# Third attention's norm inside the combine before it, and a feed-forward's last upward products in thirds

**Trace summary.** The page is one execution under the profiler, slowest core; times in us unless marked ns, Lnnn a source line. Parts: engine busy times, 40 slices in busy tenths (PEclk is TensorE's granted clock), DMA queues, the critical chain, the costliest instruction groups (busy, mean ns, idle before and its releaser), DMA issues. The chain is left out here.

```text
span 3283.9 us, 60250 instructions
## 1 busy us (share of the span) xinstructions
PE 2876.8 (88%) x21018; PEld 2569.8 (78%) x21018; DVE 2219.4 (68%) x5794; ACT 1495.7 (46%) x3235; POOL 1555.7 (47%) x1511
## 2 busy tenths in 40 slices
PE   8979999999999898895798987659997868977798
PEld 6869999999999787794587876647776756966697
DVE  6667777777777677665735667558886765664655
ACT  3246566666565523344524334435544434433442
POOL 2345555656565305634600446458884456450044
PEclk9989999999999899897799987869998878988899
DMA  4022122221212300363004333810001462560533
GB/s 150 1 69 72 55 71 56 57 67 55 69 56 71 121 1 20 97 225 100 20 0 176 98 118 106 244 35 2 2 2 56 169 159 77 183 208 2 205 99 105
DMA packets 147763, 285.78 MB, mean 87 GB/s; under 512 B 20673, under 2 KB 70209, under 8 KB 144385
## 3 DMA queue, kind: packets, MB, share of 16 engines
q1 hardware_dynamic: 113602, 211.57, 19.6%
q0 software_dynamic: 21216, 57.96, 6.7%
q10 hardware_dynamic: 12672, 12.58, 1.1%
HBM read 191.59 MB, written 90.45 MB: 86 GB/s over the span
## 5 line engine op out<-in xcount | busy, mean ns | idle before, releaser
L1669 POOL DMA_INDIRECT MXG<-dxn,IDX x250 | 237.1, 948 | 213.8 <-PE bank L1235 167.6
L1679 POOL DMA_INDIRECT YG<-dyo,POSI x192 | 187.6, 977 | 188.3 <-DMA dyo<-YS 112.9
L2589 POOL TENSOR_SCALAR SX<-SX,MN 128x256 f32<-128x256 f32 x256 | 233.8, 931 | 55.7 <-DVE MN L2513 55.7
L1520 POOL TENSOR_TENSOR SHL<-SGS,SHH 128x512 fp32r<-128x512 f32 x36 | 48.9, 1358 | 435.1 <-ACT SHH L1327 432.9
L1054 POOL TENSOR_TENSOR HL<-HID,HH 128x512 fp32r<-128x512 f32 x56 | 72.5, 1294 | 256.0 <-ACT HH L1021 255.5
L2513 DVE CUSTOM_DVE_ANT_0 SX<-bank,FMASK 128x128 f32<-128x128 f32 (+1 forms) x512 | 155.9, 350 | 50.2 <-PE bank L2403 50.0
L1363 ACT ACTIVATE GH<-bank 128x256 fp32r<-128x256 f32 x250 | 95.9, 384 | 174.9 <-PE bank L1235 173.6
L535 PE MATMUL bank<-MWH,GH 128*128 x500 | 173.0, 346 | 0.0
L535 PE MATMUL bank<-MWH,SHH 128*128 128x256 f32 x352 | 110.7, 314 | 57.9 <-POOL SHL L1520 24.3
L535 PE MATMUL bank<-XTH,WH 128*128 128x512 f32 (+1 forms) x384 | 154.4, 402 | 4.0 <-DVE HF L1065 2.3
L537 PE MATMUL bank<-MWH,GL 128*128 x500 | 157.4, 315 | 0.0
(11 more groups left out here) (459 smaller groups left out, 11474.9 us busy)
## 6 DMA issues: line engine op xcount, KB each, us to landing
dyo<-YS SPq DMA_DIRECT2D x250, 128.0 KB
RAW<-in_wheads SPq DMA_DIRECT2D x68, 320.0 KB, 5.9
BB<-dgates SPq DMA_DIRECT2D x68, 256.0 KB, 3.6
GB<-dgates SPq DMA_DIRECT2D x68, 256.0 KB, 4.3
RAW<-in_eL SPq DMA_DIRECT2D x32, 304.0 KB, 3.0
dkeptL<-MWL SPq DMA_DIRECT2D x32, 304.0 KB
dkeptL<-MWH SPq DMA_DIRECT2D x32, 304.0 KB
MWH<-dkeptL SPq DMA_DIRECT2D x8, 1216.0 KB, 13.4
```

The lines of the kernel that those rows point to most:

```text
L1669: nc.gpsimd.indirect_dma_start(MXG[:, n % XGS, :], None, dxn, bass.IndirectOffsetOnAxis(ap=IDX[:, b:b + 1], axis=0)).then_inc(x_in[n % XGS ...
L1679: nc.gpsimd.indirect_dma_start(YG[:, i % YGS, :], None, dyo[0:m.blocks * P, :], bass.IndirectOffsetOnAxis(ap=POSI[:, c * NT + t:c * NT + t ...
L2589: nc.gpsimd.tensor_scalar(part, part, MN[:, n % RING2, 1:2], None, ALU.subtract).then_inc(s_less1, 1)
```

**Timings so far.**

| what | us |
|---|---|
| median of 3 runs | 3284.03 (3283.84 to 3290.91) |
| profiled execution: its time, its span | 3285.58, 3283.9 |
| first feed-forward, from one expert's additions to the next, with an upward product between | 4.18 |
| one upward product of 12 matmuls in L3's late steps on TensorE | 2.75 |
| one downward product of 12 matmuls there | 1.53 |
| L3: last addition to x ends, third attention may start | 2936.7 |
| TensorE's busy share, 2890 to 2900, 2930 to 2940, 2940 to 2950 | 100%, 17%, 56% |
| granted clock of TensorE in these | 1.00, 0.79, 0.50 |

**Reference program.**

```python
x = x + 0.5 * _L0_ffn_ref(_layernorm(x), ...)    # twice: ahead of and behind the first attention
...
x = x + 0.5 * _L3_ffn_ref(_layernorm(x), ...)    # 8 experts, 2 of them per row, and a shared part 704 wide
x = x + _L3_attn_ref(_layernorm(x), ...)         # linear attention with gates
x = x + 0.5 * _L3_ffn_ref(_layernorm(x), ...)    # the same weights again

def _L0_ffn_ref(x, ...):                         # 7 routed experts, 1 shared
    shared_sum = jax.vmap(_ffn, in_axes=(None, 0, 0))(flat_x, shared_w1, shared_w2).sum(0)
    ...                                          # the rows that each expert keeps, and their weights w
    routed_sum = jnp.zeros_like(flat_x).at[sel_idx].add(jax.vmap(_ffn)(inp, routed_w1, routed_w2) * w[:, :, None])

def _L3_attn_ref(x, Wq, Wk, Wog, Wig, g_weight):
    q = silu(x @ Wq.T) * SCALE;  k_sig = sigmoid(x @ Wk.T);  gf = log_sigmoid(-k_sig)
    o = _gla(q, k_sig, x, gf)                    # x itself is the value
    go = o @ Wog.T + x @ Wig.T
    return rms(o) * g_weight * go * sigmoid(go)
```

**Change tried.** The third attention becomes "tailed" like the others. Its norm group g runs in the loop of the mixture ahead of it, at the slot k of the group's last tile (4, 7, 9, 14): moments and root at k, scaling at k + 1, transposes and parts at k + 2. Its normed rows go to OS, which lies where that mixture's low weights were, so the scaling waits until these are stored in memory; SyncE stores the low parts of all kept weights and waits for them before it stores the high ones. In the first feed-forward one more upward product stands ahead of the loop, and the last eight are cut in thirds of four matmuls, one third in each of the loop's first 24 turns.

```diff
@@ -97,9 +97,10 @@
 
         return max(0, (w + 1) * self.J - self.early)
 
-    def front_of(self, g):
-
-        return max(self.slot_of(GROUP * g + GROUP - 1), self.late + g)
+    def front_of(self, g, nx=None):
+
+        ready = self.slot_of(GROUP * g + GROUP - 1)
+        return ready if nx and nx.kind == 'attn3' else max(ready, self.late + g)
 
     def slot_of(self, t):
 
@@ -388,8 +389,8 @@
         QB = r.put('QB', [P, NGC, B, GC])
         ATA = r.put('ATA', [P, TRI // GC, B, GC])
         AT = r.put('AT', [P, 2, TRI])
+        OS = r.put('OS', [P, NT, D])
         XG = r.put('XG', [P, NT, D])
-        OS = r.put('OS', [P, NT, D])
         GTH = r.put('GTH', [P, 2, KC, S], F32R)
         GTL = r.put('GTL', [P, 2, KC, S], F32R)
         SQS = r.put('SQS', [P, 2, 2])
@@ -463,11 +464,11 @@
         gg_gate, os_done = sem('gg_gate'), sem('os_done')
 
 
-        stages, kept, kept_all, loads, others, fills = [], {}, 0, 0, 0, 0
+        stages, kept, kept_all, low_kept, loads, others, fills = [], {}, 0, 0, 0, 0, 0
         pieces = steps = ln = tr = l0 = moe = rt = added = blocks = xd = gates = 0
         for s in STAGES:
             kind, _, name = s.partition(':')
-            tailed = len(stages) and stages[-1].kind == 'moe' and kind in ('moe', 'attn1', 'attn2')
+            tailed = len(stages) and stages[-1].kind == 'moe' and kind in ('moe', 'attn1', 'attn2', 'attn3')
             st = Stage(kind, name, (pieces, steps, ln, tr, l0, moe, rt, added, blocks, xd, gates), tailed)
             if tailed:
                 stages[-1].next = st
@@ -548,10 +552,10 @@
             return range(GROUP * g, GROUP * (g + 1)), slice(GROUP * g, GROUP * (g + 1))
 
         def rows_of(st, t):
-            return XNR[:, t % GROUP, :] if st.tailed else XN[:, t, :]
+            return OS[:, t, :] if st.kind == 'attn3' else XNR[:, t % GROUP, :] if st.tailed else XN[:, t, :]
 
         def banks_of(st):
-            return TURN_BANKS if st.routed else RING
+            return TURN_BANKS if st.routed else (4, 5) if st.kind == 'attn3' else RING
 
         def tables_vector(dve):
             dve.wait_ge(ld_c, 112)
@@ -612,7 +616,9 @@
 
         def front_norm(act, st, g):
             act.wait_ge(ln_rs, GROUPS * st.ln + g + 1)
-            if st.tailed and g:
+            if st.kind == 'attn3':
+                act.wait_ge(w_kept, 16 * st.low_kept)
+            elif st.tailed and g:
                 act.wait_ge(turned, st.tr * HALF + 2 * g)
                 if st.kind == 'moe':
                     act.wait_ge(xn_out, 16 * (GROUPS * st.moe + g))
@@ -948,9 +955,17 @@
 
         SEARCH = len(SHIFTS)
         PAIR_BANKS = (6, 4)
+        PARTS = 3
+        UPS_AHEAD = EARLY_UPS + 4
+        assert NW + EXPERTS - 1 < UPS_AHEAD + (EXPERTS - 3) // PARTS
 
         def expert_of(x):
             return x // L0_E, 1 + x % L0_E
+
+        def spread(i):
+
+            s = UPS_AHEAD + i // PARTS
+            return (s, i % PARTS) if s < NW + EXPERTS else (0, 0)
 
         def l0_tensor(pe, st):
             front_tensor(pe, st)
@@ -960,6 +975,20 @@
                 if s >= 2:
                     pe.wait_ge(h_done, st.steps + s - 1)
                 up_tensor(pe, st, j, s % 2, w * W).then_inc(up_done, 1)
+
+            def up_part(s, part):
+
+                w, j = expert_of(s - NW)
+                if part == 0:
+                    piece_there(pe, st, j)
+                    pe.wait_ge(h_done, st.steps + s - 1)
+                for n in range(4 * part, 4 * part + 4):
+                    m, k, c = n // 6, n // 3 % 2, n % 3
+                    col = j * st.f.cols + (m * KC + k) * P
+                    last = nc.tensor.matmul(bank[2 * m + s % 2][:, :], (WL if c == 2 else WH)[:, col:col + P],
+                                            (XTL if c == 1 else XTH)[:, k, w * W:(w + 1) * W], start=n % 6 == 0, stop=n % 6 == 5)
+                if part == PARTS - 1:
+                    last.then_inc(up_done, 1)
 
             def shared_out(w):
                 pe.wait_ge(h_ready, st.steps + w + 1)
@@ -995,9 +1024,11 @@
             up(EARLY_UPS + 1)
             ranks0_tensor(pe, st)
             up(EARLY_UPS + 2)
+            up(EARLY_UPS + 3)
             for i in range(EXPERTS):
-                if EARLY_UPS + 3 + i < NW + EXPERTS:
-                    up(EARLY_UPS + 3 + i)
+                s, part = spread(i)
+                if s:
+                    up_part(s, part)
                 down(i)
 
         def l0_scalar(act, st):
@@ -1038,11 +1069,13 @@
             high(0)
             high(1)
             silu(EARLY_UPS + 2)
+            silu(EARLY_UPS + 3)
             for i in range(EXPERTS):
                 if i + 2 < EXPERTS:
                     high(i + 2)
-                if EARLY_UPS + 3 + i < NW + EXPERTS:
-                    silu(EARLY_UPS + 3 + i)
+                s, part = spread(i)
+                if s and part == PARTS - 1:
+                    silu(s)
 
         def l0_pool(pool, st):
 
@@ -1112,12 +1145,14 @@
             product(EARLY_UPS)
             keep0_weights(dve, st, product)
             product(EARLY_UPS + 2)
+            product(EARLY_UPS + 3)
             dve.wait_ge(shared_done, NW * (st.l0 + 1))
             dve.wait_ge(l0_made, 6 * (st.l0 + 1))
             for i in range(EXPERTS):
                 added(i)
-                if EARLY_UPS + 3 + i < NW + EXPERTS:
-                    product(EARLY_UPS + 3 + i)
+                s, part = spread(i)
+                if s and part == PARTS - 1:
+                    product(s)
 
         FILLS = 8
         LOGIT, COUNT = 4, 5
@@ -1288,9 +1323,9 @@
                     down(b - 3 * LAGS, cols[b - 3 * LAGS])
 
             nx = st.next
-            for k in range(m.front_of(GROUPS - 1) + (5 if nx else 1)):
+            for k in range(m.front_of(GROUPS - 1, nx) + (5 if nx else 1)):
                 for g in range(GROUPS if nx else 0):
-                    done = m.front_of(g)
+                    done = m.front_of(g, nx)
                     if k == done + 2:
                         front_turn(pe, nx, 2 * g)
                         front_turn(pe, nx, 2 * g + 1)
@@ -1387,11 +1422,11 @@
             if not m.gated:
                 nc.scalar.sem_inc(b_act, m.blocks)
             nx = st.next
-            for k in range(m.front_of(GROUPS - 1) + (4 if nx else 1)):
+            for k in range(m.front_of(GROUPS - 1, nx) + (4 if nx else 1)):
                 if k < m.late:
                     shared_scalar(act, st, m.early + k)
                 for g in range(GROUPS if nx else 0):
-                    done = m.front_of(g)
+                    done = m.front_of(g, nx)
                     if k == done + 2:
                         front_high(act, nx, 2 * g)
                         front_high(act, nx, 2 * g + 1)
@@ -1614,12 +1649,12 @@
                     keep(b - 3 * LAGS)
 
             nx = st.next
-            for k in range(m.front_of(GROUPS - 1) + (3 if nx else 1)):
+            for k in range(m.front_of(GROUPS - 1, nx) + (3 if nx else 1)):
                 tiles = [t for t in range(NT) if k == m.slot_of(t)]
                 if k < m.late:
                     shared_product(dve, st, m.early + k)
                 for g in range(GROUPS if nx else 0):
-                    done = m.front_of(g)
+                    done = m.front_of(g, nx)
                     if k == done + 1:
                         front_deviations(dve, nx, g)
                     if k == done + 2:
@@ -1703,6 +1738,7 @@
             if st.keeps:
                 for j in range(m.blocks // 2, m.pieces):
                     keep_piece(sp, st, 1, j)
+                sp.wait_ge(w_kept, 16 * (st.kept + m.pieces))
                 for j in range(m.pieces):
                     keep_piece(sp, st, 0, j)
 
...
```

More of the change, by code:

```diff
@@ L129, in __init__ @@
         self.keeps, self.cached = False, False
-        self.kept, self.loads, self.others, self.fills = 0, 0, 0, 0
+        self.kept, self.low_kept, self.loads, self.others, self.fills = 0, 0, 0, 0, 0
         (self.pieces, self.steps, self.ln, self.tr, self.l0, self.moe, self.rt, self.added, self.blocks, self.xd, self.gates) = before
@@ L479, in build @@
                 kept[name] = kept_all
+            st.low_kept = low_kept
+            if st.keeps:
+                low_kept = st.kept + (st.f.J if st.f else st.m.pieces)
             if st.cached:
@@ L632, in front_turn @@
                 pe.wait_ge(xt_lo, st.tr * HALF + p - len(banks) + 1)
-            turn_pair(bank[banks[p % len(banks)]], XNR if st.tailed else XN, p, GROUP if st.tailed else NT)
+            ring = st.tailed and st.kind != 'attn3'
+            turn_pair(bank[banks[p % len(banks)]], XNR if ring else OS if st.tailed else XN, p, GROUP if ring else NT)
         def front_high(act, st, p):
@@ L1637, in moe_vector @@
                 for g in range(GROUPS if nx else 0):
-                    if k == m.front_of(g):
+                    if k == m.front_of(g, nx):
                         front_moments(dve, nx, g)
```

(2 more changed lines are left out.)

**Estimate beforehand.** First feed-forward paced by TensorE, then VectorE's additions; third attention's norm delays a nearly always busy TensorE, later products paced by GpSimd. 3284.0 - 8.8 + 11 = 3286 us, range 3270 to 3298.

**Effect.** The kernel needs nearly the same time, 0.24% more.

| | us |
|---|---|
| before, median of 23 runs beside the change | 3285.49 (3277.66 to 3296.71) |
| with the change, median of 23 runs | 3294.50 (3286.28 to 3303.20) |
| ratio | 1.0024, interval 1.0016 to 1.0031 |
| span of the profiled execution, before and after | 3283.9 and 3291.6 |

The change makes the kernel 0.24% slower (the medians stand 9.0 us apart). Two stretches moved, one each way. A single trace scatters besides: L3's combine before the third attention starts 14.4 us earlier than before in the trace of the change, of which the first feed-forwards explain 9.4, and 10.1 to 14.7 us earlier in the traces of the experiments. So the traces are used for the lengths of stretches, and the repeated runs for the whole.

What follows compares the result with a forecast made beforehand.

Steps and rivals of the forecast that it cites:

- what the early norm loses on balance: Third attention: last whole row about 23 us later, 12 us gained from there to the first products' end, net 11 us lost.
- The thirds in the first feed-forward: First feed-forward, two executions: 71.1 us become 66.6 us with 24 steps of 2.37 us; gain 4.4 us each, 8.8 in all.
- The order of waits in the combine: Combine's shared steps: root waits about 5 us for moments, next Silu about 2.5 us late, then norm, then TensorE's transposes wait.
- The price of the combine: Combine before third attention: three groups at 7 to 8 us each, so the last whole row comes about 23 us later.
- The gain behind the combine: Last row to first products' end: 32 us becomes about 17 us, paced by GpSimd's six weight pieces, plus 3; 12 gained.
- The table loads: ScalarE in the combine: a load of 1.28 us before each root and one more before the next Silu.
- The ordered stores: Stores of weights, ordered, end well before the last combine and cost nothing.
- The way to the other side: Groups' waits hide in TensorE's queue, only transposes (1 us each) add to the tail: 9 us gained, 3266 us; faster: 0.22.

**Why the prediction held: two opposite terms, one of them too small.**

The change made the kernel 0.24% slower (3294.5 against 3285.5 us, medians of 23 runs each); the forecast was 3286 us, no clear difference, within a range, 3270 to 3298 us, that holds the measured time. That range is three times as wide as the measured loss, and the forecast expected a loss of 2 us, where 9.0 were measured: its chain of causes was right in the main, but what the early norm loses on balance was put at 11 us and measured 19.3. The main cause of the loss is that TensorE waits, inside L3's late steps, for rows that ScalarE has not scaled yet. With the change it stood still three times ahead of a group's transposes, 13.7 us in all, where it had waited for nothing but 1.7 us before. With nothing changed but the place of these transposes (and of the high and low parts made of them), one slot later, the kernel took 3277.8 us instead of 3294.5, each beside its own runs of before (ratios 0.9981 and 1.0024).

**The thirds in the first feed-forward: right in sum, by two errors that cancel.** The step was that a loop of nine turns bound by TensorE (4.18 us) and nineteen bound by VectorE (1.76 us) becomes 24 turns of 2.37 us, 4.4 us gained per execution. The turns measured 2.35 us (three in 7.06), and each execution gained 4.7 us. But the loop before took 69.2 us, not the 71.1 of the sum (after the ninth long turn the next additions followed in 2.30 us, not 4.18), so that the loop gained 5.8 us where 7.2 were booked; and the product moved ahead of it cost 1.1 us where 2.7 were booked. That the two cancel is luck. With this part alone the kernel took 3273.1 us against 3282.6, ratio 0.9969 (0.9955 to 0.9984), 10 us for a forecast of 8.8.

**The order of waits in the combine: right, and its lengths for the first group only.** Moments, then root, then the next Silu late, then the scaling, then transposes at the head of TensorE's queue: the trace shows just this chain. In the first group the root came 5.35 us after its step's Silu had started (forecast 5), and the next Silu 6.87 us behind that Silu, where these steps are 4.18 us apart: 2.7 us late (forecast 2.5). In the second and third group the root came 7.3 and 8.1 us after, and the next Silu 4.7 and 5.4 us late. The forecast took each group by itself, but VectorE's queue chains them: in the third group's step the second group's high and low parts (k + 2 = 9) stand ahead of the third group's moments, the low parts alone from 2923.31 to 2924.60.

**The price of the combine: too small, 23 us for a measured 29.0.** This is the term that was too small, by 6.0 of the 8.3 us that the early norm lost beyond the forecast; the other 2.3 are those of the gain behind the combine. Waits and transposes of the three groups cost 6.1, 5.4 and 7.4 us (forecast 5.7 each), together 18.9 against 17.1: the third group's wait was 5.7 us alone. The waits for hidden lows and for the sums rose from 1.7 to 6.5 us, 4.8 us (forecast 3 to 4.5). And the forecast priced everything at the full clock: in the wait the granted clock fell from 1.00 to 0.50 (2.4 to 1.2 GHz), and the three upward products behind the transposes took 4.40, 3.52 and 4.62 us instead of 2.75, 4.3 us that no term had. 18.9 + 4.8 + 4.3 = 28.0 of the 29.0 us. The transposes themselves took some 1.75 us per group where eight of them took 1.04 at the full clock, so the lower clock is in all some 6.4 of the 29.0 us. The Trainium skill, "TensorE: Matmul & The Clock Gate", section "What's actually happening", describes these two clock levels and that an idle spell brings the lower one; the trace agrees (0.50 behind the wait of 4.3 us, 512-column matmuls 0.43 us apart there, 0.23 us at 1.00). With TensorE kept busy by idle matmuls in the waits, the first group's clock stayed at 1.00 and gained 1.9 us; in the others little was gained, since the idle matmuls outlasted the wait or the clock fell all the same, and the combine was still 73.0 us long. What the clock costs in all three groups is thus worked out from rows, not shown by a run.

**The gain behind the combine: right in kind, 9.7 us for a forecast 12.** The forecast took the raw weights' load from the trace of before (5.6 us) and GpSimd's six pieces as the pace. They did set the pace; but GpSimd started 6.5 us after the last addition instead of 5.6, was done with its last piece at 2969.4, 18.1 us after the last addition, and the products ended 4.3 us behind that, where 17 and 3 us had been booked.

**The table loads: a real part, a small one.** The forecast named two loads of 1.28 us per group. With a copy in place of the root for three groups, which needs no table, the combine shrank by 2.9 us of the 29.0; in the first group only the load behind the root delayed anything. The Trainium skill, "ScalarE: Activation LUTs", section "What ACT_TABLE_LOAD costs", gives about 2.66 us for a switch, load and drain together. The trace of this change doesn't show a second part: from the load's start to the start of the Silu behind it were 1.30 us (2888.64 to 2889.94).

**The ordered stores: as forecast, no cost seen.** They are in the kernel with the norm behind the late steps as well: its waits in the late steps are those of before, and its combine is longer than before by 6.6 us, which VectorE's work for the norm fills (2.5 and 4.2 us). Alone they were not tried.

**The way to the other side** was that the waits hide in TensorE's queue and only the transposes count, 3266 us. They did not hide. The kernel with the transposes a slot later is the nearest to it, and took 3277.8 us: it still lost 13.2 us in the combine (where TensorE waited 7.6 us for hidden lows, for 1.7 us of waits in all before) and gained 10.3 behind it, so that its gain of 0.19% is the feed-forward's 0.31% less what the attention's part still lost.

Was the early norm ever worth it? In none of the forms tried. With the norm behind the late steps the sum of combine and first products was 81.7 us, with the transposes a slot later 81.4, and 78.5 before. A reason shown is that VectorE, which the norm needs, works for the combine too: the norm's moments and lows stand ahead of additions in its queue (combine 53.0 instead of 46.4 us even with TensorE's waits in its late steps as before).

**What to carry to other kernels.**

Work that is put into the steps of a busy engine must have its data ready when that engine reaches it; count how many queues the data passes between the step that makes it ready and the place where it is consumed, look at what other groups put into these queues in the same step, and try one slot more than looks enough: here one slot was worth 16 us. Spreading a large product over many turns pays where the turns alternate between two engines as the limit: price it by the two kinds of turn. And when two parts of a change are forecast with opposite signs, measure each alone, since the small sum says nothing of either.

**What the runs showed of the hardware.**

Behind three waits of TensorE of 3.7, 4.3 and 5.7 us the granted clock stood at 0.50 instead of 1.00, and it rose again some 3 to 5.5 us after the matmuls had started again. A wait of 2.4 us (before 2905.81) left it at 1.00, but in the run with matmuls on a constant it fell to 0.50 behind a wait of 2.0 us (third group), so the length of the last wait alone doesn't tell. In that run's first group it stayed at 1.00. A change of ScalarE's table cost its 1.28 us and 0.02 us more in these traces, and nothing where ScalarE was waiting anyway.
